# Bank 3 of the first LSTM pass: bias by a TensorE product, gates opened straight from PSUM

### What is the reference?

```python
xz = jnp.einsum('ntd,dk->ntk', x, Wx) + b        # D = 512, 4H = 2048
def step(carry, xz_t):
    prev_h, prev_c = carry
    z = xz_t + prev_h @ Wh
    ai, af, ao, ag = jnp.split(z, 4, axis=1)
    i, f, o, g = sigmoid(ai), sigmoid(af), sigmoid(ao), tanh(ag)
    next_c = f * prev_c + i * g
    next_h = o * jnp.tanh(next_c)
    return (next_h, next_c), next_h
```

### Which lines change?

In the first pass alone, bank 3 gets its bias inside PSUM: row 0 of a 128 x 512 tile of zeros holds the bias rounded to float32r, row 32 the rounded rest, and a product of a matrix of ones with this tile adds both to every row. ScalarE opens the gates of bank 3 from PSUM. VectorE copies the bank to z_old behind the second cell update (`keep_last`), and this copy is now what frees the bank. Banks 0 to 2 are treated as before.

```diff
+                last_bias = h_hi[:, :, :].rearrange("p b j -> p (b j)")
+                ones_r = sb("ones_r", [P, P], F32R, mem)
...
+                        def open_last(s):
+                            act.wait_ge(first.summed, 4 * s + HB)
+                            opened = z[:, HB - 1, :].rearrange("p (g j) -> p g j", g=4)
+                            nc.scalar.activation(gates[:, HB - 1, 0:3, :], opened[:, 0:3, :], ACT.Sigmoid)
+                            nc.scalar.activation(gates[:, HB - 1, 3, :], opened[:, 3, :], ACT.Tanh).then_inc(first.gates_ready, 1)
...
-                            for b in range(HB):
+                            for b in range(HB - 1):
                                 open_gates(first, s, j, b)
+                            open_last(s)
                             squash(first, s, 0)
...
+                        last_row = bias_row[:, :].rearrange("p (g b j) -> p b g j", g=4, b=HB)[:, HB - 1]
+                        last_parts = last_bias.rearrange("p (g j) -> p g j", g=4)
+                        dve.tensor_copy(ones_r[:], ones[:]).then_inc(last_bias_ready, 1)
+                        dve.memset(last_bias.bitcast(F32), 0.0).then_inc(last_bias_ready, 1)
+                        dve.wait_ge(bias_in, 16)
+                        dve.wait_ge(last_bias_ready, 2)
+                        for n in (0, 32):
+                            dve.tensor_copy(last_parts[n:n + 1], last_row[n:n + 1]).then_inc(last_bias_ready, 1)
+                        dve.wait_ge(last_bias_ready, 4)
+                        dve.tensor_tensor(last_parts[32:33], last_row[32:33], last_parts[32:33].bitcast(F32),
+                                          ALU.subtract).then_inc(last_bias_ready, 1)
                         split_x(0, 0)
                         dve.wait_ge(bias_in, 16)
-                        for b in range(HB):
+                        for b in range(HB - 1):
                             add_bias(0, 0, 0, b)
...
+                        def keep_last(s, j):
+                            dve.wait_ge(first.gates_ready, 4 * s + HB)
+                            dve.tensor_copy(z_old[:, j, HB - 1, :, :], bank(HB - 1)).then_inc(first.pre_ready, 1)
...
                             update_cell(first, s, 1)
+                            keep_last(s, j)
                             form_h(first, s, 1)
...
-                            for b in range(HB):
+                            for b in range(HB - 1):
                                 add_bias(s, i, j, b)
                             first_cells(s, i, j, more, cell)
...
                         def project_hi(s, j, b):
                             pe.wait_ge(first.pre_ready, 4 * s - 4 + b + 1)
+                            if b == HB - 1:
+                                pe.matmul(z[:, b, :], ones_r[:], last_bias, start=True, stop=False)
                             for k in range(KC):
-                                pe.matmul(z[:, b, :], xt_hi[:, j, k, :], columns(wx_hi, k, b), start=(k == 0), stop=False)
+                                pe.matmul(z[:, b, :], xt_hi[:, j, k, :], columns(wx_hi, k, b),
+                                          start=(k == 0 and b < HB - 1), stop=False)
...
-                                                 stop=(k == KC - 1))
+                                                 stop=(k == KC - 1 and b < HB - 1))
                                 if k == KC - 1:
+                                    if b == HB - 1:
+                                        pe.wait_ge(last_bias_ready, 5)
+                                        last = pe.matmul(z[:, b, :], ones_r[:], last_bias, start=False, stop=True)
                                     last.then_inc(first.summed, 1)
```

More of the change, by code:

```diff
@@ L291, in sinkhorn_lstm @@
                 first.x_turned = sem("x_turned")
+                last_bias_ready = sem("last_bias_ready")
                 first.xt_hi_ready = sem("xt_hi_ready")
```

### Where does the old version spend its time?

One profiled execution on the slowest core, in us unless ns is written; L12 is line 12 of the kernel. 1 busy time (PEld: TensorE's weight loads), 2 busy tenths in 40 slices (PEclk: granted clock), 3 DMA queues, 4 the chain that ended last, 5 costly groups with the idle time before them and its releaser, 6 DMA issues.

```text
span 1522.7 us, 32789 instructions
## 1 busy us (share of the span) xinstructions
PE 1422.3 (93%) x11677; PEld 980.5 (64%) x11677; DVE 972.6 (64%) x2423; ACT 615.0 (40%) x1657; POOL 241.8 (16%) x368
## 2 busy tenths in 40 slices
PE   3599999999879999999999999999999999669997
PEld 3544444444457777777788888888777777445664
DVE  7866666666667777775545545544477777565445
ACT  7811010101245555554433433333355555344444
POOL 0011111111212232110222221101111111111111
PEclk9899999999899999999999999999999999689999
DMA  5021111112588888877877777765599996556664
GB/s 235 11 82 41 55 46 50 54 42 62 224 325 302 303 300 305 310 282 277 296 264 280 286 263 281 259 226 198 203 308 325 311 323 219 187 186 220 237 239 151
DMA packets 96516, 326.33 MB, mean 214 GB/s; under 512 B 10974, under 2 KB 10982, under 8 KB 73312
## 3 DMA queue, kind: packets, MB, share of 16 engines
q1 hardware_dynamic: 94896, 315.93, 58.1%
q10 hardware_dynamic: 1584, 9.96, 1.6%
HBM read 175.66 MB, written 149.42 MB: 213 GB/s over the span
## 4 chain that ended last, share of the span: by engine, by line
PE 83%; DVE 9%; DMA 3%; ACT 3%; issue 1%; SPq 0%; POOL 0%; ACTq 0%; DVEq 0%; POOLq 0%
PE z L1477 28%; PE z L1402 11%; PE z L1414 10%; PE z L1465 7%; PE z L1466 7%; PE z L1460 7%; PE z L1616 4%; PE p_s L1454 2%; PE p_b L1454 2%; PE z L1558 2%; DVE gates L1106 2%; DVE gates L1108 1%; DVE w_raw L1101 1%; PE z L1473 1%; ACT turned L744 1%
## 5 line engine op out<-in xcount | busy, mean ns | idle before, releaser
L1477 PE MATMUL z<-weights,ht 128*128 128x512 f32 x1808 | 482.4, 411 | 8.4 <-DVE ht L1125 5.1
L1477 PEld LDWEIGHTS z<-weights,ht 128*128 128x128 f32 x1808 | 333.3, 194 | 108.6 <-DVE ht L1125 22.7
L807 ACT ACTIVATE gates<-z_old 128x384 f32<-128x384 f32 x256 | 132.3, 517 | 263.2 <-DVE z_old L1090 207.5
L1465 PE MATMUL z<-lows,xt 128*128 128x512 f32 x512 | 205.6, 402 | 0.0
L1466 PE MATMUL z<-weights,xt 128*128 128x512 f32 x512 | 200.1, 391 | 0.0
L1090 DVE TENSOR_TENSOR z_old<-z,z_old 128x512 f32<-128x512 f32 x128 | 81.8, 685 | 141.4 <-PE z L1477 141.1
L1402 PE MATMUL z<-k_part,u_parts 128*3 128x512 bf16 x2976 | 169.5, 379 | 2.0 <-ACT turned L744 2.0
L1414 PE MATMUL z<-turned,v_parts 128*3 128x512 bf16 x2976 | 169.2, 379 | 0.0
L812 ACT ACTIVATE gates<-cell 128x256 f32<-128x256 f32 x228 | 95.6, 419 | 94.5 <-DVE cell L1113 94.4
L670 POOL TENSOR_TENSOR g_new<-g_old,ht 128x512 f32<-128x512 f32 x48 | 62.3, 1299 | 441.8 <-PE z L1477 441.8
L1460 PE MATMUL z<-weights,xt 128*128 128x512 f32 x496 | 125.9, 396 | 2.7 <-DVE z_old L1083 2.7
(11 more groups left out here) (153 smaller groups left out, 1823.8 us busy)
## 6 DMA issues: line engine op xcount, KB each, us to landing
z_old<-z_scratch SPq DMA_DIRECT2D x82, 1024.0 KB, 4.9
z_scratch<-z_old SPq DMA_DIRECT2D x64, 1024.0 KB, 3.9
g_old<-g_scratch SPq DMA_DIRECT2D x82, 256.0 KB, 3.1
z_scratch<-w_raw SPq DMA_DIRECT2D x18, 1024.0 KB, 12.0
xt_scratch<-xt SPq DMA_DIRECT2D x32, 512.0 KB, 3.0
g_scratch<-g_new SPq DMA_DIRECT2D x50, 256.0 KB, 2.1
turned<-in_x_dram SPq DMA_DIRECT2D x8, 1024.0 KB, 12.0
e_step<-in_x_dram SPq DMA_DIRECT2D x32, 256.0 KB, 2.8
```

Source lines behind the costliest of these rows:

```text
L807: nc.scalar.activation(gates[:, b, 0:3, :], opened[:, 0:3, :], ACT.Sigmoid)
L1465: pe.matmul(z[:, b, :], xt_hi[:, j, k, :], columns(wx_lo, k, b), start=(k == 0), stop=False)
L1477: last = pe.matmul(z[:, b, :], ht[:, j, 2 * q + k, :], columns(wh_hi, 2 * q + k, b), start=(starts and q + k == 0), stop=(q + k == 2))
```

### What were the times without the change?

| what | value |
|---|---|
| median of three runs (range) | 1523.86 us (1523.05 to 1527.23) |
| the profiled execution, its own time | 1524.51 us |
| its span in the trace | 1522.7 us |
| granted TensorE clock, mean of the span | 0.977 of full |
| busy TensorE / VectorE / ScalarE / GpSimd | 1422.3 / 972.6 / 615.0 / 241.8 us |
| the bias add of the first pass (L1083) | 128 instructions, 419.9 to 698.6 us of the span |
| chain that ended last, by engine | TensorE 83%, VectorE 9%, DMA 3%, ScalarE 3% |

### What did the forecast say?

TensorE was taken to bound the first pass at 8.6 us a step; 0.28 us late plus 0.23 us work against 0.44 us free, with restart, gave about +0.1 us, +3 us over 31 steps: 1527.2 us, range 1522 to 1533.

### Did it help?

New time over old: 1.033, so slower.

| | before | after |
|---|---|---|
| median time, us (range) | 1523.89 (1523.05 to 1527.23) | 1575.19 (1575.07 to 1576.12) |
| profiled execution, us; its span | 1524.51; 1522.7 | 1576.12; 1574.3 |
| busy TensorE / VectorE / ScalarE, us | 1422.3 / 972.6 / 615.0 | 1445.2 / 1013.1 / 609.3 |
| chain that ended last: TensorE / VectorE | 83% / 9% | 72% / 17% |

The changed kernel takes 1.033 times as long (95% interval 1.0316 to 1.0344): 51 us more, far outside the range of the prediction. VectorE does as many operations a step as before, since the add of bank 3 has become a copy, and yet it is 40 us busier.

What follows compares the result with a forecast made beforehand.

Steps and rivals of the forecast that it cites:

- TensorE has 0.44 us free in each step in front of the second half of h: First pass, TensorE before the transpose of h: 0.44 us free per step, into which the extra 0.23 us product goes.
- The late release of bank 3: First pass: bank 3 free at 607.4, wanted by TensorE at 607.14; about +0.1 us a step, +3 us over 31 steps.
- The sum: Per step of the first pass: 0.28 us late, 0.23 us more work, 0.44 us free; about +0.1 us with the restart.
- VectorE gains: First pass: one 0.69 us add before the cell goes; last cell update at 606.35 instead of 606.78, cycle not shortened.
- The set-up before the pass costs nothing: Before the first pass: the set-up lies in front of VectorE's idle time and adds 0 us.
- The other outcome that the prediction allowed: First pass: copy ends before bank 3 is wanted, product vanishes in the gap, earlier cell brings h forward; 1522 us.

### Why was the prediction wrong?

The main cause of the 51 us is a collision of VectorE with GpSimd that the change brought about. VectorE's gate multiplies read two SBUF tiles each and are held while a GpSimd operation that reads SBUF is running: its add of x, and the subtraction that follows it in 16 of the steps. Before, these two ran beside VectorE's bias adds, which read PSUM, and were over at 604.58 us, 0.07 us before the first multiply. In the changed kernel they lay on top of the multiplies, which took 1.37 and 1.51 us instead of 0.42. Delaying GpSimd's operations in the otherwise untouched kernel before, so that they met the multiplies, cost 29.8 us alone. With the product, the new order and the late copy all kept, but x loaded ahead of the store of z and GpSimd's operations moved off the multiplies, 1575.19 us came down to 1536.61 us.

The steps of the prediction, one by one:

- *TensorE has 0.44 us free in each step in front of the second half of h, and the extra product of 0.23 us fits there.* Right. With the product alone added and VectorE's copy of bank 3 in the old place of the add, steps took 8.61 us as before, and the kernel 1526.61 us.
- *The late release of bank 3 costs about 0.1 us a step, 3 us in all.* Right only where nothing collides: with GpSimd moved off the multiplies the steps took 8.71 instead of 8.61 us, 2.7 us over 29 steps, and the last two steps of the changed kernel's pass, free of GpSimd, took 8.73 and 8.74 us. Held multiplies made the copy later still: in the pass of the changed kernel TensorE stood idle 13.6 us in front of bank 3, on top of 15.2 us in front of the first half of h. (The sum also has a small slip: a copy done at 607.4 and a bank wanted at 607.14 make 0.26 us and not 0.28.)
- *VectorE gains, and the last cell update comes at 606.35 instead of 606.78.* This is the step that failed. It moved VectorE's operations forward and kept their lengths, without asking what GpSimd does at that time. The add that was removed had kept the multiplies behind GpSimd's work. In the changed kernel the first multiply did start earlier, 2.09 us instead of 2.66 us after the first bias add, and ended late. 29 steps of the pass grew by 43.7 us. With x loaded earlier and GpSimd's operations off the multiplies, 41.0 us of these are gone, 35.6 us of them by the earlier load alone. TensorE itself never waited for x in these steps, so the load acts through GpSimd.
- *Left out: what the store of z holds up.* The program has SyncE issue the store ahead of the load of x. The store waited for the late copy, the load behind it landed later, and GpSimd's add began 1.89 us after the first bias add instead of 0.05 us. This made a collision of a few tenths one of 2 us. Putting the load of x in front of the store gave back 34 us of the 51 (1541.18 us). The same queue seems to cost more at the start of the second pass: behind the 29 steps, the changed kernel took 7.4 us longer than the kernel before, and the two variants that kept the late copy 4.7 and 8.1 us longer. That the queue causes this second part is read from the trace and was not tested alone.
- *The set-up before the pass costs nothing.* Nothing in the traces speaks against it: of the 51.6 us by which the span grew, 43.7 lie in the 29 steps and 7.4 behind the pass, which leaves 0.5. With the product alone, 2.2 us more did come up ahead of the steps, but as much came up there in the kernel before with GpSimd delayed, which has none of the new set-up.

The other outcome that the prediction allowed, that h comes forward and the kernel gains, did not occur either: even without a collision the second half of h stays behind ScalarE's cast of x, and the step is not shorter (8.71 us).

The Trainium skill's page "SBUF — State Buffer", section "Who interferes with whom", has the rule behind this: a VectorE instruction with two SBUF inputs contends with a GpSimd instruction that reads SBUF, one with at most one SBUF input, outside its 2-port modes, does not, and the second to be issued blocks until the first is done. The traces agree: held multiplies ended 0.28 and 0.29 us after GpSimd's end, while in the kernel before the bias adds, with one operand in PSUM, took 686 ns beside GpSimd's operations, and 684 ns in the changed kernel.

### What carries over to other kernels?

When an operation is taken out of an engine's sequence, ask what the next ones were shielded from by it: lay the other engines' busy stretches over the new times, GpSimd's above all where VectorE reads two SBUF tiles. A wait that costs 0.1 us a step by itself can cost several tenths once the path runs through it, as TensorE's 0.49 us in front of bank 3 shows. Follow what hangs on a semaphore that now comes later through the whole issue queue: not just the store that waits for it, but each load that stands behind the store and whatever starts when that load lands. A gain of some tenths in a step can put two engines on each other that missed one another by 0.07 us.

### What did the runs show of the hardware?

- A held VectorE instruction shows no more idle time in front of it than one that is not held (0.21 us before a multiply of 1.37 us and before one of 0.42 us alike): the wait is in its length. It is the mean of its group that gives it away (829 and 678 ns in the changed kernel, 699 and 752 ns in the kernel before with GpSimd delayed, against 418 and 420 ns before).
- The two engines take turns. GpSimd's second operation, started while a held multiply was finishing, took 1.47 us instead of 1.30, and the next multiply was held by it in turn. So two GpSimd operations in a row held two multiplies, for 2.0 us together (1.37 + 1.51 - 2 x 0.42).
